# ScalarE rows in the second update, head sums as matmul columns, W_o's bias carried by second-layer rows

## The diff under test

- `norm_rows`: W_l's right-hand side gets 8 more columns that sum the 32 columns of each head; they stay in SBUF (`head_sums`, copied by ScalarE), and z is stored without them. `HeadGram` reads them where it reduced its rows.
- `second_features`: the bias `bo` is added to every edge row as it leaves PSUM; the row that nodes without edges read holds `bo` and a denominator of 1. `AttentionRows` no longer adds the bias.
- `second_update`: ScalarE normalises from a scale and a bias, five input buffers, loops written out; `sel` has 257 columns, and the sum goes to a tile of its own and only to `out`.
- `chosen_layers`: a second gather for each tile reads the sum from `out`.

```diff
 def norm_rows(nc, T, C):
-        z_t = sb(c, nc, "a_z", [P, NZ, J, ZW])
+        z_t = sb(c, nc, "a_z", [P, NZ, J, ZH])
...
-                sp.dma_start(rows(T["z"], g), z_t[:, g % NZ]).then_inc(z_out[g % NZ], 16)
+                sp.dma_start(rows(T["z"], g), z_t[:, g % NZ, :, 0:ZW]).then_inc(z_out[g % NZ], 16)
...
-                    o = pe.matmul(pz[i % 4][:, 0:ZW], tr_t[:, i % 2, k, :], C["wl"][:, k, :], start=(k == 0),
+                    o = pe.matmul(pz[i % 4][:, 0:ZH], tr_t[:, i % 2, k, :], C["wl"][:, k, :], start=(k == 0),
...
+            def sums(g):
+                act.wait_ge(s_z, g * J + J)
+                act.copy(C["head_sums"][:, g * J * HEADS:(g + 1) * J * HEADS].rearrange("p (j h) -> p j h", j=J),
+                         z_t[:, g % NZ, :, ZW:ZH]).then_inc(s_hm, 1)
...
 class HeadGram:
-            v.tensor_reduce(self.hm[:, :], heads, AX.X, ALU.add).then_inc(self.s_step, 1)
-            v.wait_ge(self.s_step, g * 3 + 1)
+            hm = self.C["head_sums"][:, g * J * HEADS:(g + 1) * J * HEADS]
...
 class AttentionRows:
-        v.tensor_tensor(x, x, self.bo[:, :].unsqueeze(1).to_broadcast([P, J, D]), ALU.add).then_inc(S["b"], 1)
-        v.wait_ge(S["b"], g + 1)
...
 def second_features(nc, T, C):
+            sp.wait_ge(S["lone"], 1)
+            sp.dma_start(T["sums2"][EP:EP + P, :], lone[:, :]).then_inc(S["lone"], 16)
+            sp.wait_ge(S["lone"], 17)
...
-                    v.tensor_copy(hp_t[:, t % NS, i % EU, :], php[i % 4][:, 0:EW2]).then_inc(S["hp"], 1)
+                    v.tensor_tensor(hp_t[:, t % NS, i % EU, :], php[i % 4][:, 0:EW2], bo[:, :], ALU.add).then_inc(S["hp"], 1)
...
 def second_update(nc, T, C):
-    NB = 4
+    NB, NR = 5, 4
...
-                sp.dma_start(rows(T["out"], g), row_t[:, b, :, D:2 * D]).then_inc(outs[b], 16)
+                sp.dma_start(rows(T["out"], g), out_t[:, g % NR]).then_inc(outs[g % NR], 16)
...
+            def norm(g):
+                act.wait_ge(S["rs"], g + 1)
+                after(act, outs[g % NR], 32 * (g // NR))
+                for j in range(J):
+                    i = act.activation(row_t[:, g % NR, j, 0:D], x_t[:, g % NB, j, :], ACT.Identity, bias=nb[:, g % 2, j:j + 1],
+                                       scale=rs[:, g % 2, j:j + 1])
+                i.then_inc(S["xn"], 1)
...
+            root(0)
+            for g in range(G):
+                norm(g)
+                if g + 1 < G:
+                    root(g + 1)
...
-                for j in range(J):
-                    i = v.tensor_scalar(row[:, j, 0:D], x[:, j, :], mv[:, b % 2, j, 0:1], rs[:, j:j + 1], ALU.subtract, ALU.mult)
-                step.then(i)
-                v.tensor_tensor(row[:, :, D:2 * D], x, row[:, :, 0:D], ALU.add)
...
+                v.scalar_tensor_tensor(nb[:, g % 2], mv[:, g % 3, :, 0], -1.0, rs[:, g % 2], ALU.mult, ALU.mult).then_inc(S["rs"], 1)
...
+                v.tensor_copy(row[:, :, D], wt[:, :])
+                v.tensor_tensor(out_t[:, g % NR], x, row[:, :, 0:D], ALU.add).then_inc(S["row"], 1)
...
+            variance(0)
+            for g in range(G):
+                scales(g)
+                if g + 1 < G:
+                    variance(g + 1)
+                write(g)
...
 def chosen_layers(nc, T, C):
+                for j in range(J):
+                    a = n * J + j
+                    pool.indirect_dma_start(xo[:, n % NX, j, :], None, T["out"],
+                                            bass.IndirectOffsetOnAxis(ap=C["row_i"][:, 0, a:a + 1], axis=0)).then_inc(o_in[n % NX], 16)
...
-                    i = v.scalar_tensor_tensor(y[:, j, :], y[:, j, :], x[:, j, 2 * D:2 * D + 1], x[:, j, D:2 * D], ALU.mult, ALU.add)
+                    i = v.scalar_tensor_tensor(y[:, j, :], y[:, j, :], x[:, j, D:D + 1], xo[:, n % NX, j, :], ALU.mult, ALU.add)
```

More of the change, by code:

```diff
@@ L52 @@
 SB = 20
-SW = 2 * D + 1
+SW = D + 1
 SCOLS = SB * J
@@ L60 @@
 BW = D + 2 * EXPERTS
+ZH = ZW + HEADS
 TW = P + NP // P
@@ L183, in norm_rows @@
         s_z = sem(c, nc, "a_s_z")
+        s_hm = sem(c, nc, "a_s_hm")
         s_fill = sem(c, nc, "a_s_fill")
@@ L216, in _ @@
             pool.wait_ge(s_zf, 1)
-            pool.dma_start(T["sums0"][EP:EP + P, :], C["brow"][:, :]).then_inc(s_fill, 16)
-            pool.dma_start(T["sums2"][EP:EP + P, :], zf[:, 0:EW2]).then_inc(s_fill, 16)
+            pool.dma_start(T["sums0"][EP:EP + P, :], C["brow"][:, 0:ZW]).then_inc(s_fill, 16)
             pool.dma_start(T["hp2"][EP:EP + P, :], zf[:, 0:EW2]).then_inc(s_fill, 16)
@@ L222, in _ @@
                                zf[:, 0:59 * GH]).then_inc(s_fill, 16)
-            pool.wait_ge(s_fill, 16 * 7)
+            pool.wait_ge(s_fill, 16 * 6)
         @block.tensor
@@ L263, in _ @@
                     turned(i)
+                if g > 1:
+                    sums(g - 2)
+            for g in range(G - 2, G):
+                sums(g)
         @block.vector
@@ L292, in save @@
                     after(v, z_out[g % NZ], 16 * (g // NZ))
-                v.tensor_tensor(z_t[:, g % NZ, j, :], pz[i % 4][:, 0:ZW], C["brow"][:, :], ALU.add).then_inc(s_z, 1)
+                    after(v, s_hm, g - NZ + 1)
+                v.tensor_tensor(z_t[:, g % NZ, j, :], pz[i % 4][:, 0:ZH], C["brow"][:, :], ALU.add).then_inc(s_z, 1)
             variance(0)
@@ L317, in __init__ @@
         self.z_t = sb(c, nc, "h_z", [P, 2, J, KC, P + 1])
-        self.hm, self.hv, self.hsd, self.hr = (sb(c, nc, "h_" + n, [P, J * HEADS]) for n in ("hm", "hv", "hsd", "hr"))
+        self.hv, self.hsd, self.hr = (sb(c, nc, "h_" + n, [P, J * HEADS]) for n in ("hv", "hsd", "hr"))
         self.zero = sb(c, nc, "h_zero", [P, 512])
@@ L448, in vector_step @@
             v.wait_ge(self.s_z, g)
-            v.tensor_reduce(self.hm[:, :], heads, AX.X, ALU.add).then_inc(self.s_step, 1)
-            v.wait_ge(self.s_step, g * 3 + 1)
+            hm = self.C["head_sums"][:, g * J * HEADS:(g + 1) * J * HEADS]
             v.scalar_tensor_tensor(self.d_t[:, :, :].rearrange("p j (h k) -> p (j h) k", k=HC),
-                                   self.hm[:, :].unsqueeze(2).to_broadcast(wide), -1.0 / HC, heads, ALU.mult,
+                                   hm.unsqueeze(2).to_broadcast(wide), -1.0 / HC, heads, ALU.mult,
                                    ALU.add).then_inc(self.s_d, 1)
@@ L460, in vector_step @@
             v.tensor_scalar(self.hr[:, :], self.hsd[:, :], 1e-5, None, ALU.add).then_inc(self.s_step, 1)
-            v.wait_ge(self.s_step, g * 3 + 2)
+            v.wait_ge(self.s_step, g * 2 + 1)
             v.reciprocal(self.hr[:, :], self.hr[:, :]).then_inc(self.s_step, 1)
-            v.wait_ge(self.s_step, g * 3 + 3)
+            v.wait_ge(self.s_step, g * 2 + 2)
             v.wait_ge(self.z_free, g + 1)
@@ L538, in load_constants @@
         s_sum = sem(c, nc, "c_s_sum")
+        s_zero = sem(c, nc, "c_s_zero")
         s_cg = sem(c, nc, "c_s_cg")
@@ L606, in _ @@
             v.tensor_scalar(C["carry_cut_t"][:, :], pw[:, 128:128 + P], 1.0, BIG, ALU.subtract, ALU.mult)
+            v.memset(C["brow"][:, ZW:ZH], 0.0)
+            v.memset(C["wl"][:, :, ZW:ZH], 0.0).then_inc(s_zero, 1)
+            v.wait_ge(s_zero, 1)
+            for k in range(KC):
+                h = ZW + k * (HEADS // KC)
+                v.tensor_copy(C["wl"][:, k, h:h + HEADS // KC], C["heads"][:, 0:P:HC])
             v.tensor_copy(C["wl"][:, :, D:ZW], pw[:, 16:16 + KC * EXPERTS].rearrange("p (k e) -> p k e", k=KC))
@@ L809, in __init__ @@
         self.wo = sb(c, nc, "r_wo", [P, KC, D])
-        self.bo = sb(c, nc, "r_bo", [P, D])
         self.pq = [ps(c, nc, f"r_pq{n}", [P, 512]) for n in range(2)]
@@ L816, in __init__ @@
         self.q_in = [sem(c, nc, f"r_q_in{b}") for b in range(self.NQ)]
-        names = ("par", "mq", "o", "pot", "ot", "mo", "b", "x", "step")
+        names = ("par", "mq", "o", "pot", "ot", "mo", "x", "step")
         self.S = {n: sem(c, nc, "r_s_" + n) for n in names}
@@ L831, in sync_begin @@
         sp.dma_start(self.wo[:, :, :], T["wo"].rearrange("(c p) n -> p c n", p=P)).then_inc(self.S["par"], 16)
-        sp.dma_start(self.bo[:, :], T["bo"].partition_broadcast(P)).then_inc(self.S["par"], 16)
         for g in range(self.NQ):
@@ L853, in tensor @@
         S, last, HW = self.S, G * J - 1, self.HW
-        pe.wait_ge(S["par"], 32)
+        pe.wait_ge(S["par"], 16)
         for i in range(last + 3):
@@ L897, in vector_begin @@
     def vector_begin(self, v):
-        v.wait_ge(self.S["par"], 32)
+        v.wait_ge(self.S["par"], 16)
     def add(self, v, g):
@@ L2031, in second_features @@
         hp_t = sb(c, nc, "f_hp", [P, NS, EU, EW2])
+        bo = sb(c, nc, "f_bo", [P, EW2])
+        lone = sb(c, nc, "f_lone", [P, EW2])
         rz = sb(c, nc, "f_rz", [P, EU, GH])
@@ L2036, in second_features @@
         outs = [sem(c, nc, f"f_outs{b}") for b in range(NS)]
-        names = ("par", "aw", "wh", "n", "pt", "tr", "mm", "hp", "step")
+        names = ("par", "aw", "wh", "n", "pt", "tr", "mm", "hp", "step", "lone")
```

(108 more changed lines are left out.)

## What the kernel has to compute

```python
xn = layernorm(x)                                  # first stage
x = x + gnn0(xn)                                   # mean over edges of xn[src] @ W_l.T, plus xn @ W_r.T
      + mix0(xn)                                   # per head: k = w * (t - mean(t)) / (std(t) + eps) + b; kv = k.T v / N
x = x + experts(layernorm(x))
xn = layernorm(x)
x = x + gat(xn) + linear_attention(xn)             # gat: softmax over each node's edges, then a divide;
                                                   # linear_attention ends in  out @ wo + bo
xn2 = layernorm(x)
w = xn2 @ wr + br                                  # one weight for each row
sel = the 9,999 rows of largest w
y = (gelu(xn2[sel] @ w1 + b1) @ w2 + b2) * w[sel]
return xn2 + x, with y added to the chosen rows
```

## Where the time went without the edit

| | |
|---|---|
| time, median of 3 runs | 4790.62 us (4779.98 to 4791.84) |
| the profiled execution: its time, and its span | 4779.54 us, 4777.6 us |
| busy, share of the span: PE, DVE, ACT, POOL | 72%, 61%, 33%, 41% |
| DMA | 888.49 MB, mean 186 GB/s |
| `norm_rows` (z written from 38.3 to 251.8 us) | 40 groups |
| `lane_sums` (running sums from 259.9 to 613.0 us) | 47 turns, 40 with the guest's rows |
| second `edge_attention` (x2 added from 3231.7 to 3615.9 us) | 40 turns |
| `second_update` (normalising from 3680.6 to 4040.3 us) | 40 groups |
| `chosen_layers` (products from 4190.1 us) | PE busy 569.91 of 575 us |
| ScalarE, 128x256 with scale and bias from tiles (L1931) | 590 ns each, x160 |

### Profiler output for the unedited kernel

One profiled execution on the slowest core, in us unless ns is written; L12 is line 12 of the kernel. 1 busy time (PEld: TensorE's weight loads), 2 busy tenths in 40 slices (PEclk: granted clock), 3 DMA queues, 4 the chain that ended last, 5 costly groups with the idle time before them and its releaser, 6 DMA issues. The chain is left out here.

```text
span 4777.6 us, 51441 instructions
## 1 busy us (share of the span) xinstructions
PE 3426.2 (72%) x14805; PEld 2537.6 (53%) x14805; DVE 2903.3 (61%) x8282; ACT 1559.5 (33%) x3628; POOL 1958.8 (41%) x1953
## 2 busy tenths in 40 slices
PE   6867656657988999687759985977662000699998
PEld 5655535544665666444437774866551000656666
DVE  7889948861133122499958996758776998800001
ACT  2268833331122122377743331323332000022221
POOL 0066647777750000377747630027542442022221
PEclk9977768878999999899979997989996555599999
DMA  7889868743135122488957754768885887021110
GB/s 245 289 301 321 295 177 271 245 158 110 36 90 157 36 63 63 141 284 278 274 183 235 230 169 166 245 215 301 294 279 206 283 282 234 10 74 59 59 53 29
DMA packets 302140, 888.49 MB, mean 186 GB/s; under 512 B 64870, under 2 KB 113355, under 8 KB 296737
## 3 DMA queue, kind: packets, MB, share of 16 engines
q1 hardware_dynamic: 203200, 637.69, 38.9%
q0 software_dynamic: 93184, 221.17, 16.5%
q10 hardware_dynamic: 5472, 26.15, 1.3%
HBM read 452.11 MB, written 442.68 MB: 187 GB/s over the span
## 5 line engine op out<-in xcount | busy, mean ns | idle before, releaser
L1693 PE MATMUL m_py<-m_w,m_ht 128*112 128x256 f32 x1856 | 405.4, 379 | 0.0
L1677 PE MATMUL m_ph<-m_xt,m_w 128*128 128x448 f32 x928 | 367.4, 555 | 36.4 <-ACT m_xt L1726 28.1
L979 POOL DMA_INDIRECT e_msg<-t_z,k_lane_i x235 | 245.2, 1043 | 335.3 <-POOLq L92 227.0
L1848 POOL DMA_INDIRECT d_yg<-t_y,k_from x160 | 168.5, 1053 | 502.8 <-POOLq L92 454.1
L1693 PEld LDWEIGHTS m_py<-m_w,m_ht 128*112 128x112 f32 x1856 | 326.1, 177 | 69.9
L2509 DVE TENSOR_TENSOR n_yt<-n_py,n_b 128x1024 f32<-128x1024 f32 x20 | 24.5, 1225 | 530.5 <-PE n_py L2474 530.5
L1731 ACT ACTIVATE m_ht<-m_ph,m_b 128x448 f32<-128x448 f32 x224 | 133.2, 635 | 642.4 <-PE m_ph L1677 418.7
L1750 DVE TENSOR_SCALAR m_ht<-m_ph,m_b 128x448 f32<-128x448 f32 x224 | 145.5, 680 | 296.6 <-PE m_ph L1677 294.8
L2296 PE MATMUL s_pc<-s_cnt,k_ones 128*128 128x7 f32 (+1 forms) x26 | 7.7, 368 | 437.1 <-DVE s_cnt L2318 400.8
L1100 POOL DMA_INDIRECT e_msg<-t_hp,k_src_pos x235 | 243.3, 1035 | 136.3 <-DVE e_run L1222 71.3
L1743 DVE TENSOR_TENSOR m_yt<-m_py,m_b 112x1024 f32<-112x1024 f32 x56 | 68.3, 1220 | 376.7 <-PE m_py L1693 375.5
(11 more groups left out here) (405 smaller groups left out, 8965.2 us busy)
## 6 DMA issues: line engine op xcount, KB each, us to landing
t_sums<-e_run SPq DMA_DIRECT2D x94, 660.0 KB, 3.9
t_sel<-g_row SPq DMA_DIRECT2D x40, 1026.0 KB
f_s<-t_sums SPq DMA_DIRECT2D x47, 660.0 KB
t_hp<-f_hp SPq DMA_DIRECT2D x47, 645.0 KB, 3.3
t_sums<-e_run SPq DMA_DIRECT2D x47, 645.0 KB, 5.6
t_slots<-h_blank ACTq DMA_DIRECT2D x38, 672.0 KB
m_xe<-t_slots SPq DMA_DIRECT2D x56, 448.0 KB, 5.0
t_y<-m_yt SPq DMA_DIRECT2D x56, 448.0 KB
```

The costliest lines, as they stand in the source:

```text
L979: pool.indirect_dma_start(msg[:, i % NM, :], None, table, bass.IndirectOffsetOnAxis(ap=C["lane_i"][:, i, 0:1], axis=0)).then_inc(g_in[i % ...
L1677: i = pe.matmul(ph[f % 2][:, 0:NW], w1[:, k, c_, f * P:(f + 1) * P], xt[:, c_, :], start=(c_ == 0), stop=(c_ == KC - 1))
L1693: i = pe.matmul(py[b][0:R, j, :], ht[:, b, f, j * R:(j + 1) * R], w2[:, k, f, :], start=(f == 0), stop=(f == FC - 1))
L1848: pool.indirect_dma_start(yg_t[:, g % NY, j, :], None, T["y"], bass.IndirectOffsetOnAxis(ap=C["from"][:, g * J + j:g * J + j + 1], axis=0))\
```

## A guess before measuring

Each stage had its own limit: VectorE the second update, transfers capping the lane sums, SyncE's store waits the attention rows. 60 + 25 + 14 - 5 = 94 us from 4790.6 gave 4697 us, 4655 to 4735 in 8 of 10 cases.

## Measured

Run time went down by 2.5%.

| | before | after |
|---|---|---|
| time, median (lowest to highest) of 4 runs | 4787.95 us (4779.98 to 4791.84) | 4670.34 us (4663.07 to 4677.34) |
| ratio, 95% interval | | 0.9751 (0.9733 to 0.9769) |
| profiled execution, span | 4777.6 us | 4668.2 us |
| busy: DVE, ACT | 2903.3, 1559.5 us | 2753.9, 1623.6 us |
| DMA | 888.49 MB | 867.63 MB |

A forecast was written before the change was run, and what follows sets the result against it.

The forecast's parts named there:

- Second update: Second update, bound by VectorE: normalising moved to ScalarE and the loop unrolled, less one small product per group, gain 60 us.
- the loop: Second update: unrolling the loop should free another 0.2 us per group.
- The move: Second update: 59.4 us of normalising go from VectorE to ScalarE, against 7 us for added small products; put at 52 us.
- Lane sums: First lane-sum stage: VectorE loses a 48.5 us reduction, but transfers at DMA share 0.94 let only 25 us come back.
- Attention rows: Attention rows: VectorE loses 48.7 us of bias addition; SyncE's store-then-load chain stays, so only 14 us are gained.
- The costs: First stage's wider matmuls and z rows in 1 KB pieces cost 4 us, start-up and constants 1 us.
- The way to slower: ScalarE's rows in series with VectorE, DMA-heavy stages giving nothing, z's pieces costing 15 us: about 4840 us; slower 0.02.

## Looking back

### Why the prediction was right in its direction and its range, and where its steps missed

The forecast was 4697 us (4655 to 4735), faster; measured were 4670.3 us. The main cause of the gain is work taken off VectorE in the two stages that VectorE paces. Between the same instructions of the two traces the second update became 71.8 us shorter and the first lane-sum stage 47.1 us, out of 109.4 us for the whole span. With VectorE normalising the second update again the kernel took 4712.6 us, and that stage 49.1 us more; with the head sums reduced on VectorE again it took 4714.7 us, and that stage 47.3 us more.

- **Second update, forecast 60 us, measured 71.8 us.** The forecast had VectorE bounding this stage and ScalarE's rows running beside its next group; both held. With the wide stores put back the kernel took 4668.8 us, so the narrower ones bought nothing in it. The mis-sized term was the loop: 8 us were given to writing it out (0.2 us a group, a term with no row behind it), and everything but the move brought 19.3 us over the groups. In the old kernel's own trace a group takes 9.34 us in the hardware loop and 8.86 us in the last, written-out groups: 0.48 us, not 0.2. A part of this is the copy of the row weights, 369 ns in the loop and 170 ns written out, with its neighbour at 293 and 164 ns; the two overlap. The move was put at 52 us and measured 49.1; the remaining 3.4 us of the 71.8 lie at the ends of the piece, outside the groups. The Trainium skill ("Perfetto Trace Analysis", section "Optimizing Scalar/DVE Operations") says that some work may be moved to ScalarE when VectorE is saturated; the trace agrees, with VectorE busy 93% of that stage before.
- **Lane sums, forecast 25 us, measured 47.1 us.** (The guest is `HeadGram`, the work on the heads that runs inside this stage for 40 of its 47 turns.) The step that failed took the DMA share of 0.94 for a floor: "so 310 us hold about 291 us of transfers. Only part can come back". The share is no amount of work that must be done: with the reduction gone the turn of the guest fell from 8.0 to 6.8 us, by as much as the reduction had taken (1.21 us), and the same kind of transfers ran at 373 GB/s and a share of 1.00, where they had run at 323. VectorE paced this stage: it waited 6.0 us of 310 before, and ScalarE, which had waited 58.0 us for the centred rows, waited 5.6 us after. Two smaller shifts behind the guest's 40 turns nearly cancel. The last seven turns of the running sums take 12 us longer (44.8 us from the last centred rows to the last running sum, 32.7 before), with VectorE waiting for gathered rows; and ScalarE's tail went, so that the last counts, multiplied at 624.6 us before, 11 us behind the last running sum, now stand level with it at 578 us. The granted TensorE clock was no cause: at 0.79 as at 0.90 the guest's turns took 265 us in all once the reduction was gone. The Trainium skill ("Perfetto Trace Analysis", section "Identifying the Most-Contended Engine") says to judge DMA by HBM utilization, which is its rate over the peak, and not by the occupancy of its engines; these rows agree, and so does the second update, which took the same 291 us at shares of 0.84 and 0.98.
- **Attention rows, forecast 14 us, measured none (+0.3 us).** The forecast said that SyncE waits for the store of x2 to land before it loads the next tile. That was read rightly: 36 waits, 267.3 us before and 263.1 us after. What failed was "only the turns in which VectorE was later gain". No gain came of them: the addition had covered VectorE's wait for the product (0.6 us before, 19.6 us after), and the rest went into waits for queries and stores. With the addition put back the kernel took 4670.3 us, the same; with a fifth buffer for x2, which makes each load wait for the store issued one turn earlier, it took 4615.9 us, and then the addition cost 19.7 us. The Trainium skill ("DMA: Bandwidth & Descriptors", section "Anatomy of one DMA — SWDGE (gpsimd) path") says that DMA engines do not wait on semaphores and that such a wait is spent on the issuing sequencer before dispatch; the trace agrees for SyncE's queue, where everything issued behind the wait, the next queries too, had to let the store land first (8.8 us from issue to landing).
- **The costs, forecast 5 us (4 for the first stage, 1 for start-up and constants), measured 5.8 in the pieces.** The wider matmuls and the z rows in 1 KB pieces moved the first stage's last tile by 1.4 us and the first running sum by 4.2 us; 2.8 us of this are set against the lane sums' 47.1. Starting the second-layer features cost 3.5 us, which the forecast did not list: 291.8 us before, 295.2 to 295.8 us in each of the seven kernels with the new bias. The last stage, with twice the gathers, took 0.9 us more, hidden behind TensorE as forecast.
- **The way to slower**, ScalarE's rows standing in series with VectorE's work for 0.9 us more a group, did not occur: ScalarE's four rows take 2.1 us in a stretch in which VectorE has 4 us of the next group to do.

The forecast's sum was 94 us; the profiled spans gave 109.4 and the medians 117.6. Two terms were too low, by 12 and 22 us, and one too high by 14. That the errors partly cancelled is luck: without the 14 us of the attention rows, which never came, the forecast would have been about 4711 us and farther off.

### What to carry to other kernels

Price a removal by what ends last in its own stage. In the attention rows, where a queue that issues in order waited for the landing of the store that it had just issued, an engine's saving was worth nothing (48.7 us removed, 0.3 us slower), while one more buffer gave 54.4 us; and removed work may have been covering another wait, which then appears (19 us here). A DMA share of 0.94 was no floor for the lane sums' time: ask which engine or queue hands out the transfers, and how fast they have run anywhere in the kernel.

### What the runs showed of the hardware that was not expected

- The 16 DMA engines showed a share of 0.94 at 323 GB/s and 1.00 at 373 GB/s for the same mix of transfers in the lane sums, 0.85 at 286 and 0.94 at 347 GB/s in the attention rows. Between two such rows rate and share do not rise by the same factor (1.15 against 1.06, 1.21 against 1.11), so the share is no measure of the bytes moved. What fills the difference is not shown.
- A store of 512 KB took 8.8 us (median) from issue to landing while the engines moved 286 GB/s, and 8.4 us at 347 GB/s.
- In the lane-sum stage the granted TensorE clock was 0.77 (of 2.4 GHz) before and 0.79 with VectorE's reduction back. In the six kernels without the reduction it lay anywhere from 0.79 to 0.90, and the guest's turns took 265 us in each. The median product of the Gram matrix took 422 ns in the two kernels with the reduction and 275 or 276 ns in the six without. TensorE was not the last engine there, so none of this is in the gain; what sets the clock of one execution is not shown.
